# Twelve of sixteen state products of a selective scan on TensorE's two row halves, with a split last unit and a diagonal norm ahead of the experts

### What is the reference?

```python
h = patches @ W.T + b                              # 64 tokens a core, 192 features
x = h
for l in range(4):                                 # Mamba layers, DI = 384, 16 states, 16 steps
    xin, z = split(x @ inw[l].T)
    xc = silu(causal_conv4(xin))
    dt, B, C = split(xc @ xpw[l].T)                # 12, 16, 16
    dt = softplus(dt @ dtw[l].T + dtb[l])
    dA = exp(dt[..., None] * A[l])                 # token x 384 x 16
    dBu = (dt * xc)[..., None] * B[:, None, :]     # u * B, u = dt * xc
    h_t = dA_t * h_{t-1} + dBu_t                   # the scan, 16 steps per image
    y = sum_n(h_t[n] * C_t[n]) + xc * D
    x = layernorm((y * silu(z)) @ outw[l].T) * g[l] + b[l] + x
x = layernorm(h + x)
logits = x @ Wr.T                                  # top 2 of 8 experts, softmax over the two
out = sum_e(gate_e * (gelu(x @ Wi[e].T + bi[e]) @ Wo[e].T + bo[e]))
result = layernorm(x + out)
```

### Which lines change?

TensorE now makes the products of units 2 to 7 (12 states), two units at a time: the diagonal of B and the transposed u are laid out on all 128 rows, one unit of a pair on rows 0 to 63 and the other on rows 64 to 127. u is transposed by six matmuls with the identity instead of three transposes. VectorE multiplies u by B for units 0 and 1 only, and by C for units 5, 6 and 7 instead of 7 and 3. Products go to five PSUM banks in turn. The last unit is laid out by states, and scanned, multiplied by C and summed one state at a time. The copies of C are made in three pieces instead of six. The rows of ln_g are made ahead of the softplus sums and scaled there, so that the exponential of the layer norm has no bias. Ahead of the experts the norm's scale is applied by a matmul with a diagonal, and the normalized rows that the last sum needs are made on VectorE beside it. There are fewer matmuls of zeros, and the experts' output bias goes into the last sum's bank behind the last down projection.

```diff
 A_LOG_MAX = 80.0
-VAR_SCALE = 2e5
+ROOT_SCALE = 512.0
+VAR_SCALE = ROOT_SCALE ** 2
...
 U0 = tuple(sum(NU[:i]) for i in range(UNITS))
-DTA_ACT = (0, 3, 5)
-ACT_ORDER = (("D", 0), ("D", 1), ("V", 0), ("K", 0), ("K", 1), ("D", 7), ("K", 5), ("D", 4), ("D", 2), ("K", 4),
-             ("K", 2), ("K", 6), ("D", 6), ("D", 5), ("D", 3))
-DVE_ORDER = (("B", 0), ("B", 1), ("S", 0), ("S", 1), ("S", 7), ("S", 4), ("C", 7), ("B", 2), ("S", 6), ("S", 2),
-             ("S", 5), ("B", 3), ("S", 3), ("C", 3))
-POOL_ORDER = (("A", 1), ("A", 4), ("A", 7), ("A", 2), ("C", 0), ("A", 6), ("C", 1), ("C", 4), ("C", 6), ("C", 2),
-             ("C", 5))
-PE_ORDER = (("P", 7), ("P", 4), ("P", 6), ("Y", 0), ("P", 5), ("Y", 7), ("Y", 1), ("Y", 4), ("Y", 6), ("Y", 2),
-             ("Y", 5), ("Y", 3))
+DTA_ACT = (0, 4, 7)
+PE_PAIRS = ((2, 3), (4, 5), (6, 7))
+CB_GROUPS = ((0, 1), (2, 3), (4,))
+ACT_ORDER = (("D", 0), ("V", 0), ("D", 1), ("D", 3), ("K", 0), ("K", 1), ("D", 2), ("D", 5), ("K", 2), ("D", 4),
+             ("D", 6), ("D", 7))
+DVE_ORDER = (("B", 0), ("B", 1), ("S", 0), ("S", 1), ("S", 3), ("S", 2), ("S", 5), ("C", 5), ("S", 4), ("S", 6),
+             ("C", 6), ("S", 7), ("C", 7))
+POOL_ORDER = (("A", 1), ("A", 3), ("A", 2), ("A", 5), ("C", 0), ("C", 1), ("A", 6), ("C", 3), ("C", 2), ("C", 4))
+PE_ORDER = (("P", 0), ("P", 1), ("P", 2), ("Y", 0), ("Y", 1), ("Y", 5), ("Y", 3), ("Y", 2), ("Y", 6), ("Y", 4),
+            ("Y", 7))
...
 CONV_ORDER = ((0, 0), (1, 0), (2, 0), (1, 1), (3, 0), (2, 1), (1, 2), (3, 1), (2, 2), (3, 2))
+SPLIT = SCAN_ORDER[-1]
+SCANS = UNITS + NU[SPLIT] - 1
+YC_DVE = len(HC_DVE) + NU[SPLIT] - 1
...
 CONV_ACT = [c for c in range(C) if c not in CONV_DVE]
-BUSY = dict(tok=12, tok_T=1, in_first=2, x_proj=0, abs=2, softplus=1, uT=2, norm=3, in_proj=1, hT=15, logits=4)
+BUSY = dict(tok=12, tok_T=1, in_first=2, x_proj=0, abs=2, softplus=0, uT=1, norm=3, in_proj=0, hT=13, logits=2)
...
         y_in = psY[:, 0:CT].rearrange("p (c n) -> p c n", c=C)
-        bT_out = psO[0:NTOK, 0:NB_PE]
-        uT_out = psO[0:NTOK, 0:C * 128].rearrange("p (c n) -> p c n", c=C)
-        ring = (psX2, psZ, psB[:, 1, :])
+        bT_out = psO[0:NTOK, 0:2 * NB_PE]
+        uT_out = psO[:, 0:C * 128].rearrange("p (c n) -> p c n", c=C)
+        ring = (psX2, psZ, psB[:, 1, :], psO, psC[:, 0, :])
...
         def by_state(ap, i):
-            return ap.rearrange("p (c n t) -> p c n t", c=C, n=NU[i])
+            return ap.rearrange("p (n c t) -> p c n t" if i == SPLIT else "p (c n t) -> p c n t", c=C, n=NU[i])
...
                     pe.wait_ge(u_done, l + 1)
-                    pe.wait_ge(BT_done, l + 1)
+                    pe.wait_ge(BT_done, 2 * (l + 1))
+                    if l < LAYERS - 1:
+                        pe.wait_ge(gain_done, l + 1)
                     for c in range(C):
-                        mm = pe.transpose(uT_out[:, c, :], u[:, c, :], ident[:, :])
+                        for h in range(2):
+                            mm = pe.matmul(uT_out[h * NTOK:(h + 1) * NTOK, c, :], u[:, c, :], ident[:, :],
+                                           start=True, stop=True, skip_group_check=True)
                     mm.then_inc(uT_mm, 1)
-                def outer(l, i):
-                    q = SCAN_ORDER.index(i)
-                    if l == 0:
-                        pe.wait_ge(rows_set, 2)
+                def outer_pair(l, j):
...
                     pe.wait_ge(Bd_done, l + 1)
+                    q = max(SCAN_ORDER.index(i) for i in PE_PAIRS[j])
+                    if q >= RING - 1:
+                        pe.wait_ge(Cb_done, len(CB_GROUPS) * l + 2)
                     if q >= RING:
-                        pe.wait_ge(scan_done, UNITS * l + q - RING + 1)
-                    n0 = U0[i] - NB_DVE
+                        pe.wait_ge(scan_done, SCANS * l + q - RING + 1)
                     for c in range(C):
-                        mm = pe.matmul(by_state(dBu(i), i)[:, c, :, :], uT[:, c, :], Bd[:, n0:n0 + NU[i], :],
-                                       start=True, stop=True)
+                        for h, i in enumerate(PE_PAIRS[j]):
+                            rows = slice(h * NTOK, (h + 1) * NTOK)
+                            mm = pe.matmul(by_state(dBu(i), i)[:, c, :, :], uT[rows, c, :], Bd[rows, 2 * j:2 * j + 2, :],
+                                           start=True, stop=True, skip_group_check=True)
...
                     else:
-                        pe.wait_ge(hC_dve, len(HC_DVE) * l + HC_DVE.index(i) + 1)
+                        pe.wait_ge(hC_dve, YC_DVE * l + HC_DVE.index(i) + 1)
                     for n in range(NU[i]):
+                        if i == SPLIT and n > 0:
+                            pe.wait_ge(hC_dve, YC_DVE * l + HC_DVE.index(i) + 1 + n)
...
                 def residual_transposes():
-                    pe.wait_ge(uT_done, LAYERS)
...
                     for k in range(2):
-                        mm = pe.transpose(psO[0:NTOK, 256 + k * DK:256 + (k + 1) * DK], xTb[:, k, :], ident[0:DK, 0:DK])
+                        mm = pe.transpose(psZ[0:NTOK, k * DK:(k + 1) * DK], xTb[:, k, :], ident[0:DK, 0:DK])
...
                     for step, i in PE_ORDER:
-                        if (step, i) == ("Y", Y_ORDER[1]):
-                            if l < LAYERS - 1:
-                                gain_rows(l)
-                            else:
-                                residual_transposes()
-                        dict(P=outer, Y=y_sum)[step](l, i)
+                        dict(P=outer_pair, Y=y_sum)[step](l, i)
                     out_proj(l)
+                    if l == LAYERS - 1:
+                        residual_transposes()
...
                 pe.wait_ge(h_done, 1)
-                pe.transpose(psO[:, 256:256 + NTOK], hpad[0:NTOK, 0:DA], ident[0:NTOK, 0:NTOK])
+                pe.wait_ge(rdiag_done, LAYERS)
+                pe.matmul(psO[:, 256:256 + NTOK], hcent[:, 0:DA], rdiag[:, :], start=True, stop=True)
                 pe.wait_ge(h_done, 2)
-                pe.transpose(psO[:, 256 + NTOK:256 + 2 * NTOK], hpad[0:NTOK, DA:D + DB],
-                             ident[0:NTOK, 0:NTOK]).then_inc(hT_mm, 1)
+                pe.matmul(psO[:, 256 + NTOK:256 + 2 * NTOK], hcent[:, DA:D + DB], rdiag[:, :], start=True,
+                          stop=True).then_inc(hT_mm, 1)
...
                     pe.wait_ge(gateT_done, 1)
-                    pe.matmul(down[0:NTOK, :], gateT[:, :], bo_sb[:, :], start=False, stop=False, skip_group_check=True)
+                    pe.matmul(psO[0:NTOK, 0:D], gateT[:, :], bo_sb[:, :], start=True, stop=False)
...
                 halves(down_proj, 0)
-                gate_bias()
...
                 halves(down_proj, 3)
+                gate_bias()
                 pe.wait_ge(dsum_done, 1)
-                pe.matmul(psO[0:NTOK, 0:D], ident2[:, :], dsum[:, :], start=True, stop=True).then_inc(y2_mm, 1)
+                pe.matmul(psO[0:NTOK, 0:D], ident2[:, :], dsum[:, :], start=False, stop=True).then_inc(y2_mm, 1)
...
                     act.wait_ge(uT_mm, l + 1)
-                    act.activation(uT[0:NTOK, :, :], uT_out, ACT.Copy).then_inc(uT_done, 1)
-                def C_copy(l, i):
-                    act.wait_ge(C_mm, NST // NB * l + banks_to(i))
-                    m0 = sum(NU[j] for j in HC_POOL if j < i)
-                    act.activation(Cb[:, m0:m0 + NU[i], :].rearrange("p n t -> p (n t)"),
-                                   C_all[:, state_cols(U0[i], NU[i])], ACT.Copy).then_inc(Cb_done, 1)
+                    act.activation(uT[:, :, :], uT_out, ACT.Copy).then_inc(uT_done, 1)
+                def C_copy(l, g):
+                    i, n = CB_GROUPS[g][0], sum(NU[j] for j in CB_GROUPS[g])
+                    act.wait_ge(C_mm, NST // NB * l + banks_to(CB_GROUPS[g][-1]))
+                    act.activation(Cb[:, U0[i]:U0[i] + n, :].rearrange("p n t -> p (n t)"),
+                                   C_all[:, state_cols(U0[i], n)], ACT.Copy).then_inc(Cb_done, 1)
...
                         act.wait_ge(cent_done, l)
-                    act.activation(gain_sb[:, :], psO[0:NTOK, 0:D], ACT.Copy).then_inc(gain_done, 1)
+                    act.activation(gain_sb[:, :], psO[0:NTOK, 0:D], ACT.Copy, scale=ROOT_SCALE).then_inc(gain_done, 1)
...
                     act.wait_ge(lnv_done, l + 1)
-                    act.activation(rdiag[:, :], dmask[:, :], ACT.Exp, scale=lnv[:, :], bias=root_col[:, :]).then_inc(rdiag_done, 1)
+                    act.activation(rdiag[:, :], dmask[:, :], ACT.Exp, scale=lnv[:, :]).then_inc(rdiag_done, 1)
...
                         decay_rates()
+                    if l < LAYERS - 1:
+                        gain_copy(l)
...
                         dict(D=decay, K=C_copy, V=u_copy)[step](l, i)
-                    if l < LAYERS - 1:
-                        gain_copy(l)
...
                         act.preload_act_table_set("silu_and_others")
-                norm_scale(LN1)
+                norm_diag(LN1)
```

(91 more changed lines are left out.)

### What does the profiler show before the change?

How to read it: one execution, slowest core, us unless ns; L and a number is a source line. 1 busy time by engine, 2 the same in 40 slices (tenths; PEclk the granted TensorE clock), 3 DMA queues, 4 the chain that set the end, 5 groups by cost and what they waited for, 6 DMA issues and landing times.

```text
span 132.7 us, 2564 instructions; the slowest of 8 cores (131.0 to 132.7 us)
## 1 busy us (share of the span) xinstructions
PE 119.1 (90%) x877; PEld 86.8 (65%) x877; DVE 83.4 (63%) x214; ACT 67.4 (51%) x199; POOL 55.9 (42%) x85
## 2 busy tenths in 40 slices
PE   6789988997999799799979979997999999999960
PEld 2249768884976788497678849767974434646840
DVE  6626379964737996463799746379974569816121
ACT  3005878913685891268589126859811165508101
POOL 7001589940158995015799502579950000000000
PEclk9999999999999999999999999999999999999997
DMA  2996997000049799999999999700000000000000
GB/s 77 226 200 97 257 258 186 10 0 0 5 135 216 185 207 214 303 294 249 276 279 276 272 273 278 208 27 0 0 0 0 0 5 0 0 0 0 5 0 15
DMA packets 8068, 16.70 MB, mean 126 GB/s; under 512 B 1948, under 2 KB 4440, under 8 KB 8056
## 3 DMA queue, kind: packets, MB, share of 16 engines
q1 hardware_dynamic: 7256, 16.22, 48.7%
q10 hardware_dynamic: 800, 0.32, 1.3%
HBM read 16.49 MB, written 0.05 MB: 125 GB/s over the span
## 4 chain that ended last, share of the span: by engine, by line
PE 76%; ACT 8%; DVE 6%; DMA 5%; issue 2%; SPq 0%; DVEq 0%
PE psY L475 18%; PE psY L617 6%; DMA tokw_sb<-in_tok_w_dram 5%; PE psX L442 5%; PE psY L526 4%; PE psZ L366 4%; PE psO L487 4%; ACT dA L694 3%; PE psC L366 3%; PE psB L442 3%; PE psX L402 3%; PE psC L597 2%; PE psB L597 2%; PE psZ L442 2%; PE psX L419 2%
## 5 line engine op out<-in xcount | busy, mean ns | idle before, releaser
L475 PE MATMUL psY<-hs,ident 128*128 128x192 f32 x128 | 24.2, 338 | 0.1
L1073 POOL TENSOR_TENSOR hs<-hs,Cb 128x384 f32<-128x384 f32 x24 | 23.3, 996 | 0.0
L475 PEld LDWEIGHTS psY<-hs,ident 128*128 128x128 f32 x128 | 20.3, 189 | 2.1 <-POOL hs L1073 0.8
L694 ACT ACTIVATE dA<-dt,na_sb 128x60 f32<-128x60 f32 x72 | 17.8, 330 | 4.9 <-DVE dt L840 4.9
L526 PE MATMUL psY<-zeros 128*128 128x512 bf16 x58 | 17.6, 417 | 1.0 <-DVE zeros L905 1.0
L1064 POOL TENSOR_TENSOR dtA<-dt,na_sb 128x384 f32<-128x384 f32 x20 | 16.6, 850 | 1.7 <-POOL BCs L1049 1.7
L860 DVE TENSOR_TENSOR_SCAN hs<-dA,psX 128x384 f32<-128x384 f32 x12 | 11.2, 937 | 0.5
L860 DVE TENSOR_TENSOR_SCAN hs<-dA,psZ 128x384 f32<-128x384 f32 x12 | 11.3, 943 | 0.4
L700 ACT ACTIVATE dA<-dtA 128x360 f32<-128x360 f32 x20 | 9.5, 496 | 2.6 <-POOL dtA L1064 2.3
L526 PEld LDWEIGHTS psY<-zeros 128*128 128x128 bf16 x58 | 5.7, 107 | 6.6 <-issue 3.0
L1082 POOL TENSOR_TENSOR xTb<-xT,lngb_sb 96x128 f32<-96x128 f32 x4 | 1.6, 395 | 17.2 <-DVE xT L903 17.2
(11 more groups left out here) (175 smaller groups left out, 231.7 us busy)
## 6 DMA issues: line engine op xcount, KB each, us to landing
wo_sb<-in_wo_dram SPq DMA_DIRECT2D x8, 576.0 KB, 15.4
wia_sb<-in_wi_dram SPq DMA_DIRECT2D x8, 288.0 KB, 14.3
inw_sb<-in_in_w_dram SPq DMA_DIRECT2D x3, 576.0 KB, 8.0
bi_sb<-in_bi_dram SPq DMA_DIRECT2D x2, 768.0 KB
wib_sb<-in_wi_dram SPq DMA_DIRECT2D x16, 96.0 KB, 13.8
outw_sb<-in_out_w_dram SPq DMA_DIRECT2D x4, 288.0 KB, 5.9
xpw_sb<-in_xp_w_dram SPq DMA_DIRECT2D x4, 192.0 KB
wia_sb<-in_wi_dram SPq DMA_DIRECT2D x8, 96.0 KB, 14.3
```

The costliest lines, as they stand in the source:

```text
L475: mm = pe.matmul(y_in, ident[:, :], by_state(unit(hs, i), i)[:, :, n, :], start=False, stop=last, skip_group_check=True)
L694: a = act.activation(seqs(by_state(unit(dA, i), i)[:, c, n, :])[:, :, 1:T], seqs(dt[:, c, :])[:, :, 1:T], ACT.Exp, scale=na_sb[:, l, c, U0 ...
L1073: pool.tensor_tensor(by_state(unit(hs, i), i), by_state(unit(hs, i), i), Cb[:, m0:m0 + n, :].unsqueeze(1).to_broadcast([128, C, n, NTOK]), ...
```

### How long did it take before?

| | before |
|---|---|
| median of 3 runs | 134.06 us (134.04 to 134.14) |
| the profiled execution | 134.5 us, span of its slowest core 132.7 us |
| spans of the eight cores | 131.0 to 132.7 us, mean granted clock 0.990 to 1.000 |
| TensorE matmul busy | 119.1 us, 90% of the span |
| VectorE busy | 83.4 us, 63% |
| ScalarE busy | 67.4 us, 51% |
| GpSimd busy | 55.9 us, 42% |
| sum over the states (line 475) | 128 records, 24.2 us |
| products on TensorE, one PSUM bank of three (line 442, psX) | 48 records, 7.0 us |
| matmuls of zeros (line 526) | 58 records, 17.6 us |
| chain that ended last | TensorE 76%, ScalarE 8%, VectorE 6%, DMA 5% |

### Faster or slower?

New time over old: 0.976, so faster.

The kernel takes 131.03 us after the change (median of 4 runs, 130.92 to 131.21), against 134.10 us before: 3.07 us less, ratio 0.976 (95% interval 0.974 to 0.978). One of the four runs before, at 137.10 us, was a slow one; the other three lie at 134.04 to 134.14 us, and their median of 134.06 is 3.03 us above that of after.

A forecast was written before the change was run, and what follows sets the result against it. VectorE with the tail behind it was taken to bound each layer, TensorE close behind. Layers' 3.0 us plus gains behind and between them made 4.2 us; less some for new waits, 130.3 us was predicted, range 128.9 to 132.2.

The forecast's parts named there:

- a sum of 4.2 us: Whole kernel: 3.0 us from four layers plus savings behind the layers and ahead of input projections.
- That VectorE's row bounds the layer: From dt to the sum over states, VectorE with the tail behind it sets the length, TensorE close behind.
- That the halves overlap: TensorE's paired products: row halves run together, so six units cost some 2.3 us, not 4.0 us serially.
- way to the other side: Layers: halves do not overlap, each layer grows 0.5 us, kernel about 135.1 us; chance of slower 0.06.
- the tail: Layer's end: two records of the sum instead of four behind the last product, 0.36 us less per layer.
- the 0.41 us that the split was credited with: Last unit, per layer: 0.36 us of sum and 0.25 us of product saved, 0.2 us of scan added.
- 0.75 us per layer: Each layer's stage over the states: the estimated total saving, 3.0 us for four layers.
- The bias term: Experts, behind the layers: the output bias matmul leaves the path, saving 0.47 us.
- 0.2 us for the norm: Ahead of the experts: applying the norm's scale by a diagonal matmul saves perhaps 0.2 us.
- 0.4 us for two of four matmuls of zeros: Ahead of the router: two of four matmuls of zeros go, saving about 0.4 us.
- Between the layers: Ahead of the input projections: fewer matmuls of zeros may give 0.2 us.
- The 0.4 us taken off the sum: Whole kernel: allowance subtracted from the 4.2 us gain for waits that the new orders open.

### Why was the prediction right about the direction and too high about the gain?

The kernel became faster by 3.07 us, 134.10 to 131.03; 130.3 us was forecast, from a sum of 4.2 us with a little taken off.

**The main cause.** TensorE takes over two of VectorE's products u*B in every layer without growing longer, because the two units of a pair run on different row halves at the same time, and the layers give 1.9 us of the 3.07. Two runs show the two sides. With two products of the old cost put back on VectorE, every layer grew by 0.92 to 0.94 us and the kernel took 135.44 us: VectorE's row up to the product by C of unit 6 is on the path, microsecond for microsecond. With both units of a pair computed on the same 64 rows, and all else of the change kept (the second unit then holds another unit's product), every layer took 12.21 us from dt to the gate, against 11.68 with the overlap and 12.14 in the kernel before, and the kernel took 133.90 us: TensorE is then the bound, with no gap from the first product to the end of the sums. With the overlap taken away, the relief of VectorE gained nothing in the layers. A third run puts a size on the split: with the last unit whole again, a layer grew by 0.24 to 0.30 us. These are no shares of the 0.47 us per layer that add up, as VectorE also has one more product by C to make (0.47 us from start to start). One part of the change was tried in no run alone: the four records for the rows of ln_g, 0.47 us, which stood in TensorE's stream ahead of the sums, now run before dt. In the last layer of before two other records of 0.17 us stood in their place, and its stage took the same 12.14 us, so there they cost nothing; whether they would after the change is not shown.

**That VectorE's row bounds the layer.** Right. From the start of dt to the end of the last product by C it went from 11.13 to 10.78 us in the second layer, 0.35 us, where two products less, one more, a split last unit and later decays were added up to 0.4 us. After the change the row bounds the layer up to the product by C of unit 6 and no longer to its end, as told below.

**That the halves overlap.** Right, and the row it was read from carried over. It was read from the experts' matmuls, eight records of 64 rows in 0.81 us where eight of 128 rows and the same width took 1.44. The pairs of products start their twelve records within 0.67 us, and within 1.33 us when both units are put on one half. The Trainium skill, on the page "TensorE: Matmul & The Clock Gate" under "The mechanism", says that matmuls on different row tiles of the array overlap, and the trace agrees with 0.67 against 1.33 us. The forecast's way to the other side, no overlap and so 0.5 us more per layer than before, had the line of products and sums right, 9.8 us against 9.85 with both units on one half. But that line starts 2.34 us behind dt where before's products started 2.73 us behind it, so the layer grew by only 0.07 us.

**The step that failed: the tail.** The forecast gave the split last unit 0.36 us per layer, since two records of the sum instead of four would stand behind the last product. From the end of that product to the gate it was 1.01 us before and 0.90 after: 0.11 us. The last product is not what the end waits for. TensorE waits last for the product by C of unit 6 (0.31 us, to 49.42), and then twelve records of sums stand in line, 2.23 us. (The 0.18 us that the forecast took per record was a little high too, as the 5.02 us for 28 records hold waits of TensorE; with both units on one half, 32 records without a wait took 5.17 us, 0.16 us each.) With the last unit whole again, the layer grew by 0.24 to 0.30 us and not by the 0.41 us that the split was credited with in all, shorter product and longer scans included. The missing tail is most of the difference between 0.75 us per layer, as forecast, and 0.47, as measured; over four layers 1.9 us came instead of 3.0.

**Behind the layers.** The bias term was right: 0.47 us forecast, and 0.47 us less from the first up projection to the output. The way from the last gate into the experts was put at 0.6 us and gave 0.28. It was made up of 0.2 us for the norm and 0.4 us for two of four matmuls of zeros. The norm's part came (from its statistics to the matmul 1.09 us before, 0.86 after), but the matmuls with the diagonal take 0.62 us where two transposes took 0.49. The four matmuls of zeros had also hidden the router's first weight load: with 0.43 us less of them, the router's own matmuls take 0.68 us instead of 0.43, since the load now waits for the copy of the transposed tokens. With the four back, the router's own matmuls took 0.43 us again, and the way from the diagonal's matmul to the experts was 0.21 us longer: the two are worth that much.

**Between the layers** 0.2 us were forecast for matmuls of zeros, and 0.4 us came, for another reason. With all of them put back, the three ways from one dt to the next took 68.17 us against 68.11. What shortened the way is, for the larger part, the exponential of the layer norm, 439 ns before and 347 ns after, once its bias column is gone; it stands on the chain in every layer but the last, which makes 0.28 us. This is read from the two traces, as no run put the bias column back; another 0.06 us each in the second and the third layer lie between the gate and the norm's statistics, and their cause stays open. The Trainium skill, on the page "ScalarE: Activation LUTs" under "What ACT_TABLE_LOAD costs", gives about 93 ns for each per-partition operand of an activation, and the trace agrees with 92 ns.

In short, 0.25 us per layer were lost to a queue that the forecast did not look for, and what came ahead of the experts and between the layers differed from the forecast in size or in cause. The 0.4 us taken off the sum stood for waits that the new orders open; about 1.1 us in the layers and 0.3 us ahead of the experts were missing. That 0.4 us came between the layers, 0.2 us more than forecast, is luck, since the reason given was worth 0.06 us.

### What carries over to other kernels?

When work moves off one engine, ask what the next engine has in line behind the last result that it waits for: a shorter last piece helps only by the time that the whole piece would miss its turn in that queue. Here the queue was twelve records, with eight of them ahead of the last unit's; the whole product came 0.28 us after its turn, and halving it was worth 0.25 us of the 0.41 expected. When an engine is said to have room for moved work, take away the thing that makes the room (here the overlap of two row halves) in a run that keeps all the rest: the layers then took 12.21 us, no less than the 12.14 of before.

### What did the runs show of the hardware that was not expected?

By the profile's names of the records, TensorE does not start matmuls of different row halves strictly in the order of the program. With all three chunks of one unit on rows 0 to 63 ahead of all three of the other on rows 64 to 127, the trace shows the second unit's first record at 42.43 us, ahead of the first unit's fourth at 42.54, and the pair's records started within 0.99 us instead of 0.67: exchanging the loops cost 0.08 us per layer. The page "TensorE: Matmul & The Clock Gate" of the Trainium skill, under "The mechanism", says that matmuls keep program order in their starts and ends; as far as the profile's names of the records go, this run differs, and the measurement decides.

Matmuls of zeros can hide a weight load. Two of four taken from ahead of the router shortened them by 0.43 us, and 0.25 us of that came back as a load that had run under them.
